# First stage's norm applied in the wait for ScalarE, bit stage's norm in one piece, second attention's keys in halves

### What does this kernel compute?

```python
# first stage (wkv): a recurrence over tokens, k = layernorm(x), v = ctx
no = max(o, u + k); A = exp(o - no); E = exp(u + k - no)
y  = (A * p + E * v) / (A * q + E)
no2 = max(w + o, k); A2 = exp(w + o - no2); E2 = exp(k - no2)
p, q, o = A2 * p + E2 * v, A2 * q + E2, no2
# second attention (attn2): 16 heads, queries and output by int8-like weights
q = quantised(layernorm(x)) @ quantised(wq) + bq
k = ctx @ wk.T + bk; v = ctx @ wv.T + bv
x = x + tanh(g) * (quantised(softmax(q k / 4 + mask) v) @ quantised(wo) + bo)
# bit stage: gated feed-forward, inputs quantised per token, ternary weights
x = x + tanh(g) * bit_linear(silu(bit_linear(n)) * bit_linear(n)), n = layernorm(x)
```

### What does the change do?

In the first stage the normalised tile is written at the top of a block, ahead of the first product, and no longer between the denominator and the reciprocal; the statistics and the small steps are for the block after the next one. ScalarE makes e_new first. In the second attention the context for the keys comes by its own load into its own buffer; the keys' two halves use banks 0 and 1, the first half stands in the last tile of the block before, the queries' transposes stand ahead of the output projection, and the scores of tile 0 no longer wait for the update of x. In the bit stage the norm has three places and not fourteen.

```diff
@@ -289,7 +289,7 @@
 
 
                 act.wait_ge(gap_ready, b + 1)
-                for col, pair in enumerate((((a_new, -1.0), (e_new, 1.0)), ((a_old, -1.0), (e_old, 1.0)))):
+                def weights(pair, col):
                     for buf, sign in pair:
                         for c in range(KC):
                             ins = nc.scalar.activation(buf[:, c, :], gap[:, c, :], ACT.Relu, scale=sign,
@@ -298,8 +298,12 @@
                     for buf, sign in pair:
                         nc.scalar.activation(buf, buf, ACT.Exp, scale=-1.0).then_inc(wkv_exp, 1)
 
+                weights(((e_new, 1.0),), 0)
+                weights(((a_new, -1.0),), 0)
+                weights(((a_old, -1.0), (e_old, 1.0)), 1)
+
             with act.Fori(0, BLOCKS - 1) as b:
-                link.enter(b, 2)
+                link.enter(b, 3)
                 block_(b)
             link.leave(BLOCKS - 1)
             ternary_abs(act)
@@ -331,62 +335,71 @@
         def wkv_vector(dve, link, ph):
             dve.wait_ge(x_rest_in, 16)
 
-            def gaps(b, nxt):
-
-                if nxt is not None:
-                    link.mark(tile_statistics(nxt))
+            def gaps(b, steps):
+
                 dve.wait_ge(kT_ready, b + 1)
                 for c in range(KC):
                     link.mark(nc.vector.tensor_tensor_scan(o_sh[:, c, 1:BTOK + 1], w_time[:, c, :], kT[:, c, :],
                                                            0.0, ALU.add, ALU.max))
-                    if nxt is not None:
-                        norm_step(link, c, 1)
-                link.hold(0 if nxt is None else 1)
+                    if steps:
+                        norm_step(link, 7 + c, 1)
+                link.hold(1 if steps else 0)
                 link.mark(nc.vector.memset(
                     o_sh[:, :, 0:BTOK].rearrange("p c (b t) -> p c b t", b=BB)[:, :, :, 0], FAR))
-                if nxt is not None:
-                    norm_step(link, 2, 1)
-                link.hold(0 if nxt is None else 1)
+                if steps:
+                    norm_step(link, 9, 1)
+                link.hold(1 if steps else 0)
                 nc.vector.tensor_tensor(gap, o_sh[:, :, 0:BTOK], kT, ALU.subtract).then_inc(gap_ready, 1)
-                if nxt is not None:
-                    norm_step(link, 3)
+                if steps:
+                    norm_step(link, 10)
 
             def block_(b, last):
-                dve.wait_ge(wkv_exp, 4 * b + 2)
-                dve.wait_ge(vT_in, 16 * b + 16)
-
-                link.mark(nc.vector.tensor_tensor(o_sh[:, :, 1:BTOK + 1], e_new, vT, ALU.mult))
-                norm_step(link, 4, 1)
-                for c in range(KC):
-                    if c == 0:
-                        link.hold(1)
-                    link.mark(nc.vector.tensor_tensor_scan(p_sh[:, c, 1:BTOK + 1], a_new[:, c, :],
-                                                           o_sh[:, c, 1:BTOK + 1], 0.0, ALU.mult, ALU.add))
-                    norm_step(link, 5 + 2 * c, 1)
-                    link.mark(nc.vector.tensor_tensor_scan(q_sh[:, c, 1:BTOK + 1], a_new[:, c, :], e_new[:, c, :],
-                                                           0.0, ALU.mult, ALU.add))
-                    norm_step(link, 6 + 2 * c, 1)
-                dve.wait_ge(wkv_exp, 4 * b + 4)
-                link.hold(1)
-                link.mark(nc.vector.tensor_tensor(gap, a_old, q_sh[:, :, 0:BTOK], ALU.mult))
-                norm_step(link, 9, 1)
-                link.hold(1)
-                nc.vector.tensor_tensor(gap, gap, e_old, ALU.add).then_inc(den_ready, 1)
-                norm_step(link, 10)
+                now = 0 if last else 1
                 dve.wait_ge(wkv_turned, b + 1)
                 link.hold()
                 apply_statistics((b + 1) % BLOCKS)
+                dve.wait_ge(wkv_exp, 4 * b + 1)
+                dve.wait_ge(vT_in, 16 * b + 16)
+
+                link.mark(nc.vector.tensor_tensor(o_sh[:, :, 1:BTOK + 1], e_new, vT, ALU.mult))
+                if not last:
+                    link.mark(tile_statistics((b + 2) % BLOCKS))
+                dve.wait_ge(wkv_exp, 4 * b + 2)
+                for c in range(KC):
+                    if c == 0:
+                        link.hold(now)
+                    link.mark(nc.vector.tensor_tensor_scan(p_sh[:, c, 1:BTOK + 1], a_new[:, c, :],
+                                                           o_sh[:, c, 1:BTOK + 1], 0.0, ALU.mult, ALU.add))
+                    if not last:
+                        norm_step(link, 2 * c, 1)
+                    link.mark(nc.vector.tensor_tensor_scan(q_sh[:, c, 1:BTOK + 1], a_new[:, c, :], e_new[:, c, :],
+                                                           0.0, ALU.mult, ALU.add))
+                    if not last:
+                        norm_step(link, 2 * c + 1, 1)
+                dve.wait_ge(wkv_exp, 4 * b + 4)
+                link.hold(now)
+                link.mark(nc.vector.tensor_tensor(gap, a_old, q_sh[:, :, 0:BTOK], ALU.mult))
+                if not last:
+                    norm_step(link, 4, 1)
+                link.hold(now)
+                nc.vector.tensor_tensor(gap, gap, e_old, ALU.add).then_inc(den_ready, 1)
+                if not last:
+                    norm_step(link, 5)
                 dve.wait_ge(den_ready, b + 1)
                 link(nc.vector.reciprocal(gap, gap))
                 dve.wait_ge(ev_ready, b + 1)
                 nc.vector.tensor_tensor(ev_old, a_new, gap, ALU.mult).then_inc(y_ready, 1)
                 if not last:
+                    norm_step(link, 6)
                     dve.wait_ge(y_ready, b + 1)
-                    gaps(b + 1, (b + 2) % BLOCKS)
+                    gaps(b + 1, True)
                 dve.wait_ge(y_turned, b + 1)
                 residual(0, b, (bank[2], bank[3])).then_inc(x_done, 1)
 
-            gaps(0, 1)
+            link.mark(tile_statistics(1))
+            for i in range(7):
+                norm_step(link, i)
+            gaps(0, True)
             with dve.Fori(0, BLOCKS - 1) as b:
                 link.enter(b, WKV_LINKS + 1 + NORM_STEPS)
                 block_(b, False)
...
@@ -1291,15 +1305,25 @@
                     for w in range(2):
                         sp.dma_start(ctd_[:, c, :, w, :], src[:, c, bass.ds(b * BB, BB), :]).then_inc(ctd_in, 16)
 
+            def load_for_keys(b):
+                sp.dma_start(ctk, a["ctx_t"].rearrange("(c p) n -> p c n", p=P)[:, :, bass.ds(b * BTOK, BTOK)]
+                             ).then_inc(a2_in, 16)
+
             sp.wait_ge(x_done, updated(ph, 0))
+            sp.wait_ge(a2_in, 16 * A2_LOADS)
+            load_for_keys(0)
             load(0)
             with sp.Fori(1, BLOCKS) as b:
+                sp.wait_ge(k2_done, b)
+                load_for_keys(b)
                 sp.wait_ge(v2_done, BT * b)
                 load(b)
 
+        A2_LOADS = 8
+
         def attn2_prep_vector(dve, link):
 
-            dve.wait_ge(a2_in, 16 * 8)
+            dve.wait_ge(a2_in, 16 * A2_LOADS)
             for k in range(2):
                 link(nc.vector.tensor_reduce(out=ws[:, k, :], in_=w_nat[:, k, :, :], axis=AX, op=ALU.max,
                                              apply_absolute_value=True))
...
+                else:
+                    pe.wait_ge(ctd_in, 64 * b + 64)
                 for k in range(2):
                     for c in range(KC):
                         ins = nc.tensor.matmul(bank[7][:, k * DIM:(k + 1) * DIM],
...
@@ -1407,13 +1433,14 @@
                                                start=True, stop=True)
                 ins.then_inc(pv2_done, 1)
 
-            def keys(b):
-                pe.wait_ge(ctd_in, 64 * b + 64)
-                for o in range(KC):
-                    for c in range(KC):
-                        ins = nc.tensor.matmul(bank[4 + o], wkT2[:, c, o * P:(o + 1) * P], ctd_[:, c, :, 0, :],
-                                               start=c == 0, stop=c == KC - 1)
-                ins.then_inc(k2_done, 1)
+            def keys(b, o):
+                if o == 0:
+                    pe.wait_ge(a2_in, 16 * A2_LOADS + 16 * b + 16)
+                for c in range(KC):
+                    ins = nc.tensor.matmul(bank[o], wkT2[:, c, o * P:(o + 1) * P], ctk[:, c, :],
+                                           start=c == 0, stop=c == KC - 1)
+                if o == KC - 1:
+                    ins.then_inc(k2_done, 1)
 
             def query_ints(b):
                 pe.wait_ge(q_int_ready, b + 1)
@@ -1421,11 +1448,11 @@
 
             def queries(b):
                 pe.wait_ge(q_intT_ready, b + 1)
-                pe.wait_ge(k2_ready, b + 1)
-                by_weights(q_intT, wqT2, 4).then_inc(q2_done, 1)
+                by_weights(q_intT, wqT2, QUERY_BANKS).then_inc(q2_done, 1)
 
             def turn_queries(b):
                 pe.wait_ge(q2_ready, b + 1)
+                pe.wait_ge(k2_ready, b + 1)
                 for c in range(KC):
```

(56 more changed lines are left out.)

### What does the profiler show before the change?

The page is one execution under the profiler, slowest core; times in us unless marked ns, Lnnn a source line. Parts: engine busy times, 40 slices in busy tenths (PEclk is TensorE's granted clock), DMA queues, the critical chain, the costliest instruction groups (busy, mean ns, idle before and its releaser), DMA issues.

```text
span 1543.2 us, 19686 instructions
## 1 busy us (share of the span) xinstructions
PE 1237.1 (80%) x6718; PEld 696.3 (45%) x6718; DVE 965.3 (63%) x2248; ACT 497.4 (32%) x684; POOL 326.9 (21%) x334
## 2 busy tenths in 40 slices
PE   0112999999988989995887857766898999999998
PEld 0101545454544446663655523333454545455555
DVE  7998435444526325655898869975888888822222
ACT  3245222222212223332333225542454545531110
POOL 1211000000002440002345523464343333000000
PEclk9997899999999999998899967876999999999999
DMA  9100000001100011001111000003222322000000
GB/s 314 39 14 14 1 0 0 0 0 44 56 0 21 0 28 41 0 0 28 28 27 27 1 16 7 1 25 99 83 91 78 94 77 91 31 1 14 14 14 14
DMA packets 68899, 55.29 MB, mean 36 GB/s; under 512 B 25444, under 2 KB 62180, under 8 KB 68580
## 3 DMA queue, kind: packets, MB, share of 16 engines
q1 hardware_dynamic: 68196, 54.22, 11.5%
q10 hardware_dynamic: 640, 0.26, 0.1%
HBM read 39.45 MB, written 14.68 MB: 35 GB/s over the span
## 4 chain that ended last, share of the span: by engine, by line
PE 60%; DVE 20%; issue 11%; POOL 4%; ACT 3%; DMA 2%; DVEq 1%; SPq 0%; POOLq 0%; ACTq 0%
PE banks L1087 7%; PE banks L2309 7%; PE banks L704 6%; PE banks L483 5%; PE banks L487 5%; PE banks L920 4%; PE banks L1094 4%; PE banks L912 3%; PE banks L494 3%; POOL sb_work L1527 3%; PE banks L498 3%; PE banks L2274 3%; DVE sb_xn L195 2%; DVE sb_work L380 2%; DVE sb_work L2522 1%
## 5 line engine op out<-in xcount | busy, mean ns | idle before, releaser
L2522 DVE TENSOR_REDUCE sb_work<-banks 128x2 f32<-128x512 f32 x256 | 164.7, 686 | 41.3 <-PE banks L2274 39.1
L2414 ACT ACTIVATE sb_work<-banks 128x1024 f32<-128x1024 f32 x128 | 131.0, 1024 | 123.3 <-PE banks L2295 123.3
L604 DVE TENSOR_TENSOR sb_work<-sb_work,banks 128x512 f32<-128x512 f32 x72 | 49.5, 688 | 113.2 <-ACT sb_work L571 113.2
L1527 POOL TENSOR_TENSOR sb_work<-sb_work,sb_consts 128x512 f32<-128x512 f32 x64 | 68.5, 1101 | 227.7 <-ACT sb_work L1471 207.7
L1087 PE MATMUL banks<-sb_work,sb_shelf 128*128 128x512 f32 x256 | 114.5, 592 | 0.0
L1063 POOL TENSOR_TENSOR sb_late<-sb_w2n 128x1024 f32<-128x1024 f32 x10 | 22.7, 2269 | 354.7 <-DVE sb_work L758 354.1
L571 ACT ACTIVATE sb_work<-banks 128x512 f32<-128x512 f32 x72 | 42.9, 596 | 166.4 <-PE banks L483 109.4
L704 PE MATMUL banks<-sb_work,sb_ctx_nat 128*64 128x512 f32 (+15 forms) x512 | 88.3, 503 | 7.8 <-DVE sb_work L766 7.8
L1166 DVE TENSOR_TENSOR sb_work<-sb_work,banks 128x512 f32<-128x512 f32 x32 | 22.0, 688 | 115.8 <-ACT sb_work L1152 115.8
L487 PE MATMUL banks<-sb_work,sb_shelf 128*128 128x512 f32 (+1 forms) x192 | 82.3, 612 | 10.2 <-DVE sb_work L647 8.6
L483 PE MATMUL banks<-sb_work,sb_shelf 128*128 128x512 f32 (+1 forms) x192 | 78.1, 594 | 0.0
(11 more groups left out here) (304 smaller groups left out, 2461.8 us busy)
## 6 DMA issues: line engine op xcount, KB each, us to landing
scratch<-sb_raw SPq DMA_DIRECT2D x32, 192.0 KB, 2.0
sb_raw<-scratch SPq DMA_DIRECT2D x32, 192.0 KB
sb_work<-scratch SPq DMA_DIRECT2D x32, 192.0 KB
sb_work<-ctx_t SPq DMA_DIRECT2D x16, 256.0 KB, 4.3
scratch<-sb_raw SPq DMA_DIRECT2D x32, 128.0 KB, 1.9
sb_work<-ctx_t SPq DMA_DIRECT2D x4, 512.0 KB, 3.6
sb_ctx_nat<-ctx SPq DMA_DIRECT2D x1, 2048.0 KB, 10.9
sb_raw<-wguT SPq DMA_DIRECT2D x1, 2048.0 KB, 15.3
```

Of the source, the lines that this page charges most:

```text
L1527: ins = nc.gpsimd.tensor_tensor(km_[:, hf, k, :, :], keys.unsqueeze(1).broadcast_to([P, 8, SEQ]), hm2.unsqueeze(2).broadcast_to([P, 8, SEQ ...
L2414: nc.scalar.activation(pt3[:, h % 2, :, :], o, ACT.Exp).then_inc(exp3, 1)
L2522: nc.vector.tensor_reduce(out=mx3[:, tc, k, 2 * hp:2 * hp + 2], in_=bank[u % 2].rearrange("p (h s) -> p h s", h=2), axis=AX, op=ALU.max).t ...
```

### What were the times without the change?

| | |
|---|---|
| time, median of 3 | 1548.59 us (1548.51 to 1552.77) |
| the profiled execution's own time | 1545.0 us |
| its span | 1543.2 us |
| busy: TensorE, VectorE, ScalarE, GpSimd | 80%, 63%, 32%, 21% |
| chain that ended last: PE, DVE, issue, POOL, ACT | 60%, 20%, 11%, 4%, 3% |
| first stage, last product of block 0, 1, 2, 3 begins | 47.40, 81.27, 115.12, 148.97 us |
| second attention, GpSimd starts on the keys of block 0, 1, 2, 3 | 718.14, 766.17, 810.37, 854.57 us |
| bit stage, GpSimd starts the bias of block 0, 1, 2, 3 | 922.88, 952.53, 982.49, 1012.60 us |

### What was expected?

The prediction took each of three stages to be bound by a serial chain across engines, not by one full engine. Gains of 31 + 7 + 3 = 41 us gave 1507.5 us, range 1498 to 1520.

### Faster or slower?

The kernel now needs 3.0% less time.

| | before | after |
|---|---|---|
| time, median | 1549.36 us | 1503.57 us (1500.96 to 1504.22, 4 runs) |
| ratio to before, 95% interval | | 0.9697 (0.9678 to 0.9716) |
| the profiled execution's own time | 1545.0 us | 1503.41 us |
| its span | 1543.2 us | 1501.6 us |
| busy: TensorE, VectorE, ScalarE, GpSimd | 80%, 63%, 32%, 21% | 82%, 63%, 33%, 22% |

What follows compares the result with a forecast made beforehand.

Steps and rivals of the forecast that it cites:

- the reciprocal would run beside GpSimd: First stage: with the apply moved ahead, the reciprocal runs from about 67.9 to 74.4, ending with GpSimd's products.
- either order of the apply and the reciprocal: First stage, kernel before: apply first or reciprocal first, both leave the next product at about 81.2.
- the first stage would gain 31 us: First stage: three periods shrink by 8.5 us each, block 0 by 7.3 less 1.4; 31 us.
- the 6.7 us a block that were forecast: First stage, each block: 6.7 us leave if the reciprocal runs beside GpSimd's three products.
- A period was forecast to lose 8.5 us: First stage: each of three periods shrinks from 33.9 to about 25.4 us.
- e_new first was worth about 0.6 us a block: First stage: apply and statistics nearly fill the wait for ScalarE; e_new coming first gives about 0.6 us more.
- the second attention would gain 7 us: Second attention: split keys, earlier queries' transposes, scores not awaiting the update; about 2 us at three boundaries, 1 at start.
- the bit stage would gain 3 us, sign open: Bit stage: fewer norm stalls under GpSimd, about 1.6 us of serial steps added; 1 us off per block, either sign possible.
- The slower case that the forecast names at 1556 us: Reciprocal held, first stage gains only about 6 us; bit stage costs 3, second attention 2 a block; slower 0.02.

### Why was the prediction right, and where a term was mis-sized?

**Main cause.** The kernel went from 1549.4 to 1503.6 us mainly because the first stage ends 34 us sooner, and that mainly because the reciprocal now runs beside GpSimd's products. Before, VectorE applied the norm in that time: its four instructions took 6.90 us instead of 1.38, and the 6.54 us reciprocal had to wait behind them. Three of the four were held: they took 2.17, 2.08 and 2.49 us, and each ended 0.15 us after one of GpSimd's three products. One took 0.40 us, as it does elsewhere; it began just before the second product. With nothing but these two orders exchanged in the kernel before, the reciprocal took 6.55 us beside GpSimd, the apply 1.38 us behind it, the stage ended 21.0 us sooner and the kernel took 1530.2 us. With all of the first stage's part alone the kernel took 1518.5 us: about 31 of the 46 us. The second attention's part alone gave 7.2 us, the bit stage's alone 2.7 us. The three add up to 41.3 us; the 4.5 us that are left to 45.8 are about as much as the intervals of the four ratios leave open (2.3 to 4.1 us to either side of each), and no run looked for more behind them.

The Trainium skill, page "SBUF — State Buffer", section "SBUF: two separate sides", says that VectorE and GpSimd share a pair of ports as an exclusive lock: whichever starts first keeps it for the whole instruction, and what takes the lock on VectorE's side are instructions in a two-port mode or, against a GpSimd instruction that reads SBUF, with two SBUF inputs. The trace agrees in that a held instruction waited for a whole GpSimd instruction: it took 2.08 to 2.49 us, about one GpSimd product of 2.17, and the second product took 2.16 us where it began just behind an apply instruction and 2.00 us where none ran. The reciprocal, with one input, took 6.55 us in each of the 16 times that it ran beside these products. The apply has one tensor input as well, and the trace does not tell in which mode either runs, so what sets the two apart is not shown here.

**That the reciprocal would run beside GpSimd.** Right. It was read from a 0.16 us reciprocal of one column a row; the large one behaved the same, 6.55 us against 6.54. The forecast also had it that in the kernel before either order of the apply and the reciprocal would leave the second block's last product at about 81.2 us. That was wrong: with the reciprocal first and nothing else changed, that product began at 70.46 us, since the apply behind GpSimd's products took 1.38 us and not 6.90. So 21 of the 34 us did not need the apply to move into the wait for ScalarE.

**That the first stage would gain 31 us.** The mechanism was right, the size 3 us low. From GpSimd's first product to the block's last one it was 13.56 us before and 6.86 after: the 6.7 us a block that were forecast. Block 0 gained 6.1 us, 5.9 forecast. A period was forecast to lose 8.5 us and lost 9.15, 9.1 and 9.8.

**That e_new first was worth about 0.6 us a block.** This term was mis-sized. The forecast priced only what was left over once apply and statistics had filled the wait. But VectorE works in order: the statistics stand behind the first product, so with the old ScalarE order that product waits 2.08 us for both Exps, and everything behind it moves. With ScalarE's old order put back in the first-stage part, a period took 26.9 us, not 24.7: 2.2 us a block, and 1523.0 us for the kernel instead of 1518.5. The two kernels' times alone, with overlapping intervals, would not show this; the first stage does, which ended 7.9 us later. So of the stage's 34 us, 21 are the reciprocal's overlap, about 5.5 what apply and statistics gain in their new places with the old order, and 7.9 ScalarE's order.

**That the second attention would gain 7 us.** The total came out, 7.2 us with this part alone (4.2 to 9.5); the places that the forecast gave it did not all show. The stage itself took 193.5 us in the profile before, 188.8 with this part alone and 185.8 after; in five profiles with the old stage it took 190.3 to 193.9 us, so the profiles show 1.5 to 5.1 us for this part alone and 4.5 to 8.1 us for the whole change. The forecast had 1 us at the start and 2 us at each of three boundaries. From the stage's first transpose to its first scores it was 17.9 us before and 17.8 after. From one block's first keys on GpSimd to the next one's, the periods were 48.0, 44.2 and 44.2 us before and 46.3, 41.2 and 44.1 after. But with the old stage the first period was anything from 44.0 to 48.0 us, the second 43.7 to 45.4 and the third 44.2 to 48.5. Only the second became clearly shorter, 41.2 us and, with this part alone, 42.1. The last block, to the first matmul of the bit stage, took 54.2 us after and 56.6 with this part alone, against 57.0 to 57.4 with the old stage.

The keys' matmuls explain little of it. They took 5.40 us at a granted clock of 0.68 before; after, the halves took 1.98 and 3.38, 1.98 and 1.94, and 1.98 and 3.42 us at the three boundaries, the long ones at 0.57; and undivided, in the kernel with the first stage's part alone, 3.70 us at 1.00 at all three. The forecast took 5.40 us as their cost, which was their cost at that profile's clock. Which of the moves in this stage (the halves, the earlier transposes, the scores that do not wait) gave how much, and what the clock added, stays open.

**That the bit stage would gain 3 us, sign open.** The sign was right. Alone it gave 2.7 us, ratio 0.9977 (0.9962 to 0.9992), with periods 0.7 to 1.0 us shorter; in the whole change's profile the stage is 5.5 us shorter. In one block before, three small steps were held for 0.7, 0.65 and 1.7 us beyond their 0.15, and one rounding took 1.33 us instead of 0.69: 3.7 us. After, two were held for 0.5 and 1.1 us: 1.6 us. The difference of 2.1 us less what the serial steps add would leave the one microsecond a block that was measured; what they add was not measured by itself. The gain at the stage's end, from the last bias to the third attention 38.1 us before, 36.8 with this part alone and 35.4 after, was not taken apart, nor why the whole change has 1.8 us more in this stage than the part alone.

**The sum.** 41 us were forecast and 45.8 measured, inside the range. In the profiles the first stage became 34.1 us shorter, the second attention 7.7 and the bit stage 5.5, 47.3 together, where 31, 7 and 3 were forecast; stages that were not changed took 5.8 us more. That the total came within 5 us is so in part luck. The slower case that the forecast names at 1556 us is not the sum of its own terms: 6 us less, and 3 and 2 us more in each of three blocks, make 1557.6, and in each of four 1562.6.

### What carries over to other kernels?

Ask of each VectorE instruction that stands beside a GpSimd product whether it is held: an apply that took 1.4 us elsewhere took 6.9 us here, while a reciprocal of 6.5 us cost nothing. Put what is not held beside GpSimd, and what would be held into a wait for another engine. When a wait is filled with work, check whether that work itself stands behind the result that was waited for; if so, the order in which the other engine delivers can be worth as much as the filling (7.9 us against 5.5 here). Before a gain in one stage of one profile is credited to an edit, look at how far the same stage, unedited, varies over the other profiles.

### What did the runs show of the hardware that was not expected?

The granted clock over the same eight matmuls, the undivided keys of the second attention at its three boundaries, differed between profiles whose edits lay elsewhere. In the kernel before it was 0.68 each time, and they took 5.38 to 5.40 us. With the first stage's part alone it was 1.00 each time, and they took 3.70 us. With the bit stage's part alone it was 1.00, 1.00 and 0.64, for 3.71, 3.70 and 5.74 us. Ahead of one of the slow ones, in the kernel before, the clock was 1.00 for 4.1 us with 2.88 us busy. The halves ran at 1.00 each time in the kernel with the second attention's part alone (1.98 and 1.94 us), but in the whole change two of the three second halves ran at 0.57 and took 3.38 and 3.42 us. So one boundary can differ by 1.5 to 2 us with no edit to it.

Stages that no edit touched differ between the profiles in steps: the mixture stage took 317.4 us before, 317.5 after, 317.3 with the second attention's part alone, but 320.8, 320.5, 320.7 and 320.7 us with the first stage's, the reciprocal first, the bit stage's part and ScalarE's old order. There is one profile of each kernel, so whether this goes with the kernel or with the execution is not shown. A difference of about 3 us in a single profile is therefore no evidence for an edit here, except in a stretch that is steady where it is unedited, as the bit stage was with 138.6 to 139.2 us in five profiles.
